# Eight unread products ahead of the ninth round's joins in a gated delta-rule scan

## The chip, the cores and the metric

The kernel runs on the 8 cores of one Trainium2 chip, four on each of its two dies. Time is device time in microseconds (us) of the slowest core, from one launch. A core has a matrix engine (TensorE; PE in the profile, PEld for its weight loads), a vector engine (VectorE, DVE), a scalar engine (ScalarE, ACT), GpSimd (POOL) and SyncE (SP), which here only issues DMAs. The engines run side by side and wait for one another through semaphores. Two of TensorE's clock levels matter here: the profile's granted clock of 1.00 is 2.4 GHz and 0.50 is 1.2 GHz.

## The reference

Two batches of 2048 rows of 128 numbers go through a chain of layers: a mixture of experts, softmax attention, the mixture again, a routed mixture, a gated delta-rule layer, and a last mixture. The change lies in the gated delta-rule layer. Its core is a recurrence over the rows, with a state S of 32 x 64 for each of four heads:

```python
def step(S, inp):
    q_t, k_t, v_t, g_t, b_t = inp
    S = S * jnp.exp(g_t)[..., None, None]
    kv = jnp.einsum('bhk,bhkv->bhv', k_t, S)
    delta = (v_t - kv) * b_t[..., None]
    S = S + k_t[..., :, None] * delta[..., None, :]
    o = jnp.einsum('bhk,bhkv->bhv', q_t, S)
    return (S, o)
```

## The kernel before

A core owns 512 rows and computes the scan over 2048 rows, with its own rows last. The scan is cut into 16 chunks of 128 rows, numbered 0 to 15; chunks 12 to 15 are the core's own. Inside a chunk the recurrence becomes a triangular system, so each chunk and head needs the inverse of a 128 x 128 lower triangular matrix. The kernel (`delta_scan`, from L2306) makes it in three steps.

1. The 32 x 32 blocks on the diagonal are inverted column by column, chunks 0 to 7 on VectorE and chunks 8 to 15 on GpSimd (`outer_product`, `subtract_outer`). The results (`sc_T_blocks`, and their transposes in the memory named `sc_L_blocks`) go out to `T_blocks` in DRAM, and SyncE brings them back into the ring buffers `sc_Tf` and `sc_TTf` in the layout the products need (`inverses`, L2485 to L2507): seven DMAs for each set of four chunks. Their arrival is counted in `T_loaded[set]`; `PLACED` is 7 * 16, all seven.
2. `joins32` (PE, L2892) joins blocks of 32 to blocks of 64, `joins64` (L2919) joins 64 to 128. Between their halves VectorE and ScalarE copy results from PSUM to SBUF.
3. `apply` (L2940, the matmul at L2951) multiplies the inverse with the right sides, `fold` (L2968), `give` (L2977) and `carry` (L2984) take the state from chunk to chunk. VectorE's `carry` (the tile `sc_carry`, L2760) is written once in a round for chunks 0 to 14.

TensorE's order is a loop of 26 rounds, t = 0 to 25 (L3035). Round t has the second step's products for chunks t - 2 and t - 3 (`joins64`), then for chunks t and t - 1 (`joins32`), then `apply` of chunk t - 4, `fold` of t - 5, `give` and `carry` of t - 6, and in the last rounds the outputs of the own chunks. So from round 8 on a round needs the blocks of chunk 8, and the VectorE instruction `sc_carry` of round t is that of chunk t - 5: chunk 2 in round 7, chunk 3 in round 8, chunk 14 in round 19. `joins32(ca, cb)` begins with the wait, ahead of everything else that it issues:

```python
if some(ca):
    pe.wait_ge(T_loaded[ca // SET], PLACED)
    if ca >= SET:
        pe.wait_ge(TTf_ready, ca - SET + 1)
```

`SET` is 4, so the wait is new to each fourth round: set 0 in round 0, set 1 in round 4, set 2 in round 8, set 3 in round 12. Sets 0 and 1 come from VectorE's inverses, sets 2 and 3 from GpSimd's.

`keep_busy(n, w)` (L3028) issues n products of a mask with w columns of `sc_gL`, one behind the other, into PSUM bank 7 (`UNREAD`); nothing reads that bank, and the products wait for nothing. The kernel before has seven of 512 columns ahead of round 0, one of 256 columns behind `joins64` in rounds 0 to 5, and one more behind `joins32` in rounds 0 to 4.

Of the kernel before, what the change touches and what calls it, by code (L numbers as in the profile page):

```python
# [13 lines left out]
P = 128  # L14
# [2291 lines left out]
def delta_scan(nc, ident, neg_half, psum, M):  # L2306
# [9 lines left out]
    with ExitStack() as ctx:  # L2316
# [59 lines left out]
        def own(c):  # L2376

            return OWN_FROM <= c < TILES

        def some(c):  # L2380

            return 0 <= c < TILES

        def carried(c):

            return 0 <= c < TILES - 1
# [17 lines left out]
        def x2(c):  # L2404

            return area(c % SET, 256, 32)

        def y2(c):

            return area(c % SET, 0, 32), area(c % SET, 128, 32)  # L2410
# [43 lines left out]
        def rows(n, size=BLOCK):  # L2454

            return slice(size * n, size * n + size)

        def flat(ap):

            return ap.rearrange("p a b -> p (a b)")  # L2460
# [48 lines left out]
        with nc.Block() as block:  # L2509
# [350 lines left out]
            def _(pe):  # L2860
# [31 lines left out]
                def joins32(ca, cb):  # L2892
# [7 lines that stand above are left out]
                    if some(cb):  # L2900
                        pe.wait_ge(X2_ready, cb + 1)
                        pe.wait_ge(X2b_ready, cb + 1)
                    for u in range(H):
                        if some(ca):
                            for n in (0, 2):
                                ins = mm(x2(ca)[rows(n + 1), u, :], Lt[rows(n), ca, u, rows(n + 1)],
                                         Tf[rows(n), ca % T_RING, u, 0:32], start=True, stop=True)
                            if u == H - 1:
                                ins.then_inc(x2_ready, 1)
                        if some(cb):  # L2910
                            (lower, upper), h = y2(cb), cb % T_RING
                            mm(lower[32:64, u, :], TTf[32:64, h, u, 32:64], X2[32:64, cb % SET, u, :], start=True, stop=True)
                            for n in (2, 0):
                                ins = mm(upper[rows(n), u, :], X2[rows(n + 1), cb % SET, u, :], TTf[rows(n + 1), h, u, rows(n + 1)],
                                         start=True, stop=True)
                            if u == H - 1:
                                ins.then_inc(y2_ready, 1)

                def joins64(ca, cb):  # L2919


                    if some(ca):
                        for done in (Tf_ready, TTa_ready, TTd_ready):

                            pe.wait_ge(done, ca + 1)
                    if some(cb):
                        pe.wait_ge(X3_ready, cb + 1)
                    for u in range(H):
                        if some(ca):
                            ins = mm(x3(ca)[64:128, u, :], Lt[0:64, ca, u, 64:128], Tf[0:64, ca % T_RING, u, :],  # L2930
                                     start=True, stop=True)
                            if u == H - 1:
                                ins.then_inc(x3_ready, 1)
                        if some(cb):
                            ins = mm(y3(cb)[0:64, u, :], X3[64:128, cb % SET, u, :], TTf[64:128, cb % T_RING, u, 64:128],
                                     start=True, stop=True)
                            if u == H - 1:
                                ins.then_inc(y3_ready, 1)

                def apply(c):  # L2940

                    pe.wait_ge(TTf_ready, c + 1)
                    if c < ACT_SIDES:
                        pe.wait_ge(scaled_a, c + 1)
                    else:
                        pe.wait_ge(scaled_r, c - ACT_SIDES + 1)
                    if c >= 2:

                        pe.wait_ge(carry_ready, c - 1)
                    for u in range(H):  # L2950
                        ins = mm(uw(c)[:, u, :], TTf[:, c % T_RING, u, :], R[:, c % RING, u, :], start=True, stop=True)  # L2951
                    ins.then_inc(u_ready, 1)

                def turn_keys(c):

                    pe.wait_ge(Wn_ready, c + 1)
                    nc.tensor.transpose(wt(c), flat(Wn[:, c % 2]), ident[:]).then_inc(wt_ready, 1)

                def fold(c):


                    pe.wait_ge(Wn_ready, c + 1)
                    pe.wait_ge(Us_ready, c + 1)
                    if c < ACT_SIDES:
                        pe.wait_ge(kt_a, c + 1)
                    else:
                        pe.wait_ge(kt_ready, c - ACT_SIDES + 1)
                    mm(folded(c), flat(Wn[:, c % 2]), M.k[:, c, :], start=True, stop=True).then_inc(fold_ready, 1)  # L2968

                def give(c):  # L2970


                    if c >= 1:

                        pe.wait_ge(S_ready, c)
                    for h in range(H):
                        mm(new_state(c)[rows(h), :], M.k[:, c, h * KD:(h + 1) * KD], Us[:, c % SET, h, :],  # L2977
                           start=True, stop=False, skip_group_check=True)

                def carry(c):  # L2980


                    pe.wait_ge(carry_ready, c + 1)
                    mm(new_state(c), A_[:, c % 2], state(c), start=False, stop=True, skip_group_check=True).then_inc(s_ready, 1)  # L2984

                def out_a(c):

                    pe.wait_ge(spread_ready, nth_own(c))
                    pe.wait_ge(WT_ready, nth_own(c))
                    mm(ws(c), WT[:, c - OWN_FROM, :], spread[:, c % 2], start=True, stop=True, skip_group_check=True)  # L2990
                    mm(out(c), QG[:, c - OWN_FROM, :], spread[:, c % 2], start=False, stop=False, skip_group_check=True)\
                        .then_inc(ws_ready, 1)

                def out_b(c):

                    pe.wait_ge(delta_ready, nth_own(c))
                    for h in range(H):
                        ins = mm(out(c)[:, h * VD:(h + 1) * VD], At[:, c - OWN_FROM, h, :],
                                 Dl[:, c % 2, h * VD:(h + 1) * VD], start=False, stop=True, skip_group_check=True)
                    ins.then_inc(o_ready, 1)  # L3000

                def turn_out(c):

                    pe.wait_ge(o2_ready, nth_own(c))
                    pe.wait_ge(sq_ready, nth_own(c))
                    for n in range(2):
                        ins = nc.tensor.transpose(psum[:, c % SET, n * P:(n + 1) * P], M.v[:, c, n * P:(n + 1) * P], ident[:])
                    ins.then_inc(ot_ready, 1)
# [19 lines left out]
                def keep_busy(n, w):  # L3028

                    for k in range(n):  # L3030
                        mm(psum[:, UNREAD, 0:w], M.after[:], flat(gL[:, 0])[:, 0:w], start=True, stop=True)
# [3 lines left out]
                for t in range(TILES + 10):  # L3035
                    joins64(t - 2, t - 3)
                    if t < 6:
                        keep_busy(1, 2 * P)
                    joins32(t, t - 1)
                    if t < 5:  # L3040
                        keep_busy(1, 2 * P)
                    if some(t - 4):
                        apply(t - 4)
                    if own(t - 5):
                        turn_keys(t - 5)
                    if carried(t - 5):
                        fold(t - 5)
                    if carried(t - 6):
                        give(t - 6)
                        carry(t - 6)  # L3050
                    if own(t - 6):
                        out_a(t - 6)
                    if own(t - 7):
                        out_b(t - 7)
                    if own(t - 9):
                        turn_out(t - 9)
                    if own(t - 10):
                        encode(t - 10)
# [322 lines left out]
```

## Time and profile before

| | us |
|---|---|
| time before, median of 3 runs | 846.01 |
| lowest and highest of the 3 | 840.38, 852.44 |
| the profiled execution's own time | 843.03 |
| its span, on core 6, the slowest | 841.3 |
| spans of the 8 cores | 827.1 to 841.3 |
| TensorE busy, core 6 | 602.2 (72%) |

The span is from the first to the last instruction of a core; the profiled execution's time is 1.7 us more. Times in the trace are us from the start of the core's own span. The columns of a timeline are start, duration, engine, line, operation, what it writes and reads, shape and count; in brackets stands how long the engine had been idle, and what ended that. Float32 matmuls have two records in the trace for one instruction.

### The profile page before, as it was taken

What the parts mean: (1) busy time and instruction counts of PE and PEld (TensorE: products, weight loads), DVE (VectorE), ACT (ScalarE), POOL (GpSimd) and SP (SyncE); (2) the same over time, 40 slices, a digit from 0 to 9 for tenths busy, and PEclk for the clock granted to TensorE, in tenths of its full rate; (3) what the DMA queues carried; (4) which work ended last, traced back from release to release, by engine and by line L of the source; (5) the groups of instructions that cost most, each with busy time, mean ns of one, the idle gap of its engine ahead of it and who ended that gap; (6) DMA issues with size and microseconds to landing.
All of it is one profiled execution on the core that took longest, in us unless ns stands there. A gap on an engine that the chain in (4) does not pass through costs nothing. (4 is left out here: it accounts for less than half of the span.)

```text
span 841.3 us, 12457 instructions; the slowest of 8 cores (827.1 to 841.3 us)
## 1 busy us (share of the span) xinstructions
PE 602.2 (72%) x3958; PEld 477.9 (57%) x3958; DVE 492.6 (59%) x1294; ACT 376.0 (45%) x941; POOL 301.3 (36%) x400
## 2 busy tenths in 40 slices
PE   1795789999679455999995643538616799944696
PEld 0674578888667333888884222323303588843585
DVE  3688666777468862445457476665592323344575
ACT  1264467666347201445442533613391433225574
POOL 2375211100069562500421742445538721034320
PEclk9987899999959655999998655757867955675887
DMA  3550000100000011211220100001214210042231
GB/s 89 139 172 14 2 26 26 39 2 0 2 4 3 2 38 57 80 57 54 76 61 23 44 7 0 1 0 20 44 39 95 73 25 3 1 139 61 26 46 42
DMA packets 63826, 34.27 MB, mean 41 GB/s; under 512 B 29450, under 2 KB 59538, under 8 KB 63506
## 3 DMA queue, kind: packets, MB, share of 16 engines
q1 hardware_dynamic: 59172, 28.46, 13.0%
q0 software_dynamic: 2048, 4.20, 1.8%
q10 hardware_dynamic: 2544, 0.83, 0.5%
q8 instruction: 34, 0.56, 0.3%
q14 instruction: 28, 0.23, 0.1%
HBM read 21.88 MB, written 11.58 MB: 40 GB/s over the span
## 5 line engine op out<-in xcount | busy, mean ns | idle before, releaser
L621 DVE TENSOR_TENSOR attn_pTl<-psum,expert_parts 128x512 fp32r<-128x512 f32 x64 | 42.3, 683 | 29.6 <-ACT expert_parts L724 29.6
L1184 POOL DMA_INDIRECT gd_k<-slot_out,kept_slot x32 | 31.6, 986 | 67.4 <-DMA slot_out<-moe_y 40.7
L714 ACT ACTIVATE gd_k<-psum,attn_neg_bias 128x512 f32<-128x512 f32 x64 | 43.1, 686 | 15.9 <-DVE attn_neg_bias L615 15.9
L724 ACT ACTIVATE expert_parts<-psum 128x512 fp32r<-128x512 f32 x64 | 37.1, 601 | 27.7 <-PE psum L793 27.3
L1407 DVE TENSOR_TENSOR moe_hl<-psum,moe_hh 128x512 fp32r<-128x512 f32 x46 | 31.7, 689 | 24.2 <-ACT moe_hh L1590 24.0
L1701 PE MATMUL psum<-expert_parts,moe_hh 128*128 x184 | 45.1, 322 | 0.6 <-DVE moe_hl L1407 0.6
L1503 POOL DMA_INDIRECT slot_rows<-gd_k,kept_slot x32 | 31.0, 969 | 37.7 <-DVE moe_y L1416 21.3
L481 ACT ACTIVATE mix_side<-psum,mix_coef 128x128 f32<-128x128 f32 x128 | 36.3, 371 | 14.9 <-PE psum L76 14.9
L611 DVE TENSOR_REDUCE attn_chunk_max<-psum 128x1 f32<-128x512 f32 x64 | 41.1, 680 | 2.7 <-PE psum L76 2.6
L1590 ACT ACTIVATE moe_hh<-psum 128x512 fp32r<-128x512 f32 x46 | 27.4, 597 | 32.6 <-PE psum L1689 32.6
L1703 PE MATMUL psum<-expert_parts,moe_hl 128*128 x184 | 40.9, 222 | 0.0
L793 PE MATMUL psum<-ident,gd_k 128*128 128x128 f32 x256 | 37.9, 278 | 3.2 <-DVE attn_pTl L621 2.8
L793 PEld LDWEIGHTS psum<-ident,gd_k 128*128 128x128 f32 x256 | 31.1, 143 | 11.3 <-issue 5.5
L397 DVE SCALAR_TENSOR_TENSOR X<-psum,mix_coef,X 128x128 f32<-128x128 f32 x128 | 35.0, 341 | 3.6 <-PE psum L76 3.3
L76 PE MATMUL psum<-expert_parts,attn_vh 128*128 128x256 f32 x128 | 36.7, 287 | 0.0
L1701 PEld LDWEIGHTS psum<-expert_parts,moe_hh 128*128 128x128 f32 x184 | 34.9, 190 | 2.8 <-issue 0.8
L1703 PEld LDWEIGHTS psum<-expert_parts,moe_hl 128*128 128x128 f32 x184 | 35.2, 191 | 2.0
L1689 PE MATMUL psum<-ident,moe_hf 128*128 128x128 f32 x184 | 30.1, 288 | 8.7 <-ACT moe_hf L1582 8.7
L1113 POOL TENSOR_TENSOR expert_parts<-attn_staged,expert_parts 128x512 fp32r<-128x512 f32 x8 | 10.3, 1290 | 70.8 <-ACT expert_parts L1107 70.8
L76 PE MATMUL psum<-attn_pTl,attn_vh 128*128 128x256 f32 x128 | 35.4, 277 | 0.0
L76 PE MATMUL psum<-expert_parts,attn_vl 128*128 128x256 f32 x128 | 35.4, 276 | 0.0
L76 PE MATMUL psum<-attn_kh,attn_qh 128*128 128x512 f32 x64 | 29.2, 456 | 8.0 <-ACT gd_k L714 6.3
(462 smaller groups left out, 1972.4 us busy)
## 6 DMA issues: line engine op xcount, KB each, us to landing
slot_rows<-mix_nothing SPq DMA_DIRECT2D x2, 1472.0 KB, 9.0
slot_out<-moe_y SPq DMA_DIRECT2D x46, 64.0 KB, 1.6
moe_xs<-slot_rows SPq DMA_DIRECT2D x10, 256.0 KB, 3.2
attn_staged<-in_L_ffn_w_dram SPq DMA_DIRECT2D x8, 256.0 KB, 2.7
gd_expert_w<-in_L_ffn_w_dram SPq DMA_DIRECT2D x2, 1024.0 KB, 7.2
gd_expert_w<-in_L_ffn_w_dram SPq DMA_DIRECT2D x8, 256.0 KB, 7.1
ffn_coef_rows<-coef_scratch SPq DMA_DIRECT2D x8, 256.0 KB, 7.7
X<-in_x_dram SPq DMA_DIRECT2D x4, 256.0 KB, 6.3
```

Of the source, the lines that this page charges most:

```text
L76: ins = pe_nc.tensor.matmul(out, a, b, start=(start and n == 0), stop=(stop and n == 2), skip_group_check=skip)
L397: ins = nc.vector.scalar_tensor_tensor(x, out(k, e), weight(g * GT + k, e), x, ALU.mult, ALU.add)
L481: nc.scalar.activation(side[:, k, e - E // 2, :], out(k, e), ACT.Copy, scale=weight(t, e))\
L611: ins = nc.vector.tensor_reduce(cmax[:, c:c + 1], psum[:, c, :], AX.X, ALU.max)
L621: nc.vector.tensor_tensor(turned(pTl, i, c), four(TB[c % 2]), turned(pTh, i, c).bitcast(F32), ALU.subtract)\
L714: nc.scalar.activation(prob[:, c * 512:(c + 1) * 512], psum[:, c, :], ACT.Exp, bias=nbias[:, i % 2:i % 2 + 1], scale=SCALE, accum_out=rsum ...
L724: nc.scalar.activation(turned(pTh, i, c), four(TB[c % 2]), ACT.Copy).then_inc(ph_ready, 1)
L793: ins = nc.tensor.transpose(psum[:, TB[c % 2], k * P:(k + 1) * P], prob[:, cols], ident[:])
L1184: self.nc.gpsimd.indirect_dma_start(self.gathered[:, t, k, :], None, self.A["slot_out"][h], bass.IndirectOffsetOnAxis(ap=self.kept.slot[:, ...
L1407: v.tensor_tensor(hl[:, n % 2, :], psum[:, TURN[n % 2], :], hh[:, n % 2, :].bitcast(F32), ALU.subtract)\
L1701: mm(psum[:, Y[n % 2], 0:2 * D], hh[:, n % 2, rows], parts.all[:, bass.ds(cols, 2 * D)], start=(c == 0), stop=(c == FC - 1), skip_group_ch ...
L1703: ins = mm(psum[:, Y[n % 2], 0:D], hl[:, n % 2, rows], parts.all[:, bass.ds(cols, D)], start=False, stop=(c == FC - 1), skip_group_check=True)
```

## The change

One call of `keep_busy` is added in TensorE's loop. In round 8, between `joins64` and `joins32`, it issues eight products of 512 columns.

```diff
                     joins64(t - 2, t - 3)
                     if t < 6:
                         keep_busy(1, 2 * P)
+                    if t == 8:
+                        keep_busy(8, 4 * P)
                     joins32(t, t - 1)
                     if t < 5:
                         keep_busy(1, 2 * P)
```

On TensorE, at the end of round 8's `joins64` (L2930 and L2935) and the beginning of its `joins32` (L2906, L2912), this is the piece of the instruction order that differs:

```order
 L2930 MATMUL psum<-sc_Tf,sc_Lt 64x64
 L2935 MATMUL psum<-sc_TTf,sc_X 64x64
+L3031 MATMUL psum<-sc_gL,gd_masks 128x512 x8
 L2906 MATMUL psum<-sc_Tf,sc_Lt 32x32 x2
 L2912 MATMUL psum<-sc_X,sc_TTf 32x32
```

Nothing else moves on TensorE, and the order of the other engines is as it was.

## Rows read from the trace of the kernel before

**Rows 1.** The page: the span, and TensorE's granted clock in 40 slices.
```profile
span 841.3 us, 12457 instructions; the slowest of 8 cores (827.1 to 841.3 us)
...
PEclk9987899999959655999998655757867955675887
```

**Rows 2.** Spans and mean clock by core.
```profile
core 1: 841.0 us, clock 0.806
...
core 6: 841.3 us, clock 0.789
```

**Rows 3.** Waits of TensorE, core 6, 640 to 730: total, times, longest.
```profile
PE psum L2906 <- DMA sc_TTf<-T_blocks: 6.6, 1, 6.6
```

**Rows 4.** Timeline of TensorE, core 6, around that wait.
```profile
667.57 0.22 PE L2935 MATMUL psum<-sc_TTf,sc_X 64*64 64x64 f32 x1
674.37 0.26 PE L2906 MATMUL psum<-sc_Tf,sc_Lt 32*32 32x32 f32 x2 [6.58 <-DMA sc_TTf<-T_blocks]
```

**Rows 5.** Windows, core 6: stretch, length, PE busy (records), granted clock, DMA share, GB/s.
```profile
668.00:670.00 2.00, 0.00 (x0) 1.00 0.24 38
670.00:672.00 2.00, 0.00 (x0) 0.51 0.77 121
```

**Rows 6.** Windows of 5 us, core 6, the same columns.
```profile
660.00:665.00 5.00, 5.00 (x138) 1.00 0.18 67
675.00:680.00 5.00, 5.00 (x80) 0.50 0.32 50
...
725.00:730.00 5.00, 5.00 (x25) 0.50 0.01 3
730.00:735.00 5.00, 5.00 (x45) 0.85 0.00 0
```

**Rows 7.** Timeline of VectorE, core 6: sc_carry of rounds 6, 7, 8, 15 and 19.
```profile
663.58 0.29 DVE L2760 TENSOR_TENSOR sc_carry<-psum,gd_masks 128x128 f32<-128x128 f32 x1 [0.69 <-PE psum L2968]
666.60 0.29 DVE L2760 TENSOR_TENSOR sc_carry<-psum,gd_masks 128x128 f32<-128x128 f32 x1 [0.68 <-PE psum L2968]
677.52 0.29 DVE L2760 TENSOR_TENSOR sc_carry<-psum,gd_masks 128x128 f32<-128x128 f32 x1 [1.80 <-PE psum L2968]
...
713.18 0.29 DVE L2760 TENSOR_TENSOR sc_carry<-psum,gd_masks 128x128 f32<-128x128 f32 x1 [1.81 <-PE psum L2968]
...
732.13 0.29 DVE L2760 TENSOR_TENSOR sc_carry<-psum,gd_masks 128x128 f32<-128x128 f32 x1 [1.42 <-PE psum L2968]
```

**Rows 8.** Timeline of TensorE, core 6: the last unread product before the wait.
```profile
658.64 0.70 PE L3031 MATMUL psum<-sc_gL,gd_masks 128*128 128x256 f32 x2
```

**Rows 9.** Windows, core 2, TensorE, after its joins.
```profile
736.00:738.00 2.00, 0.98 (x7) 1.00 0.00 0
```

**Rows 10.** Timeline of VectorE, core 4: sc_carry of rounds 17, 18 and 19.
```profile
718.61 0.29 DVE L2760 TENSOR_TENSOR sc_carry<-psum,gd_masks 128x128 f32<-128x128 f32 x1 [2.09 <-PE psum L2968]
721.22 0.29 DVE L2760 TENSOR_TENSOR sc_carry<-psum,gd_masks 128x128 f32<-128x128 f32 x1 [0.90 <-PE psum L2968]
723.95 0.29 DVE L2760 TENSOR_TENSOR sc_carry<-psum,gd_masks 128x128 f32<-128x128 f32 x1 [0.78 <-PE psum L2968]
```

**Rows 11.** Timeline of TensorE, core 6: unread products ahead of round 0.
```profile
638.25 8.90 PE L3031 MATMUL psum<-sc_gL,gd_masks 128*128 128x512 f32 x16 [21.94 <-DMA T_blocks<-sc_L_blocks]
```

**Rows 12.** Windows, core 6, in that stretch.
```profile
642.00:644.00 2.00, 2.00 (x6) 0.82 0.80 126
```

**Rows 13.** Timeline of VectorE, core 1: sc_carry of rounds 7 and 19.
```profile
674.85 0.29 DVE L2760 TENSOR_TENSOR sc_carry<-psum,gd_masks 128x128 f32<-128x128 f32 x1 [0.68 <-PE psum L2968]
738.18 0.29 DVE L2760 TENSOR_TENSOR sc_carry<-psum,gd_masks 128x128 f32<-128x128 f32 x1 [0.96 <-PE psum L2968]
```

**Rows 14.** Waits of TensorE, core 1, 655 to 690.
```profile
PE psum L2906 <- DMA sc_TTf<-T_blocks: 4.9, 1, 4.9
```

**Rows 15.** SyncE's queue, core 6: the last DMA of set 3 is issued.
```profile
675.09 0.49 SPq L2503 DMA_DIRECT2D sc_TTf<-T_blocks  x1
```

**Rows 16.** Windows, core 6, in the last mixture.
```profile
810.00:812.00 2.00, 2.00 (x9) 0.81 0.37 20
```

## The prediction

> **What bounds the kernel now.** I read the page first. Its line of clocks shows TensorE below its full clock in several stretches, and slices 33 and 34 of 40 (about 673 to 715 us) stand at 5, half speed [rows 1]. Then the cores: cores 1 and 6 end within 0.3 us of each other, so a gain has to come on both [rows 2]. Then TensorE's waits in the scan, where the change is: one wait of 6.6 us, for the DMA that brings the inverted blocks of chunks 8 to 11 [rows 3]. The timeline places it: round 8's `joins64` ends at 667.57 + 0.22 = 667.79, and `joins32` starts at 674.37 [rows 4]. Then the windows. The clock is still 1.00 from 668 to 670 and 0.51 on average from 670 to 672, so it fell at about 670.0, some 2.3 us after TensorE went idle [rows 5]. It is 0.50 from then until about 731 (the window 730 to 735 has 0.85, that is 1.5 us at half and 3.5 us at full speed), although TensorE is busy 5.00 us of every 5 [rows 6]. So the wait of 6.6 us is the small part. The large part is some 57 us of scan at half clock behind it.
>
> What half clock costs there is read from the one VectorE instruction that each round has, `sc_carry`. Between rounds 6 and 7, both at full clock, it comes after 666.60 - 663.58 = 3.02 us. From round 8 to round 15 it comes seven times in 713.18 - 677.52 = 35.66 us, 5.09 us a round [rows 7]. A round of the same content costs 2.07 us more at half clock. In both cases VectorE stood idle before it, waiting for TensorE's `fold` (0.68 and 1.81 us), so TensorE with its handovers sets the pace of the scan and VectorE has room.
>
> **The change part by part.** It adds eight products of 512 columns on TensorE and removes nothing. There is no DMA, no wait and no semaphore in them, and they write a bank that nobody reads. They stand ahead of the wait in `joins32`. Everything of round 8 behind that wait (the joins, `apply`, `fold`, `give`, `carry`) was held by it before, so nothing is delayed that could have gone, as long as the products end before the blocks are there.
>
> Their duration: the seven products ahead of round 0 and round 0's single one of 256 columns are in a row of 8.90 us (16 records, 7.5 products of 512 columns) from 638.25 [rows 11]. The window 642 to 644 has a mean clock of 0.82: half until about 642.72, full from there [rows 12]. That is 4.47 us at half and 4.43 us at full, worth 2.24 + 4.43 = 6.67 us at full clock, or 0.89 us for a product. Eight take 7.1 us at full clock. They would take 14.2 us at half clock; but they begin with the clock at 1.00, since the row of 668 to 670 is still at 1.00, before them was work, and they leave no idle stretch in which it could fall.
>
> So on core 6 TensorE is busy from 667.79 to about 674.9, and `joins32` starts 0.5 us later than it did. Set 3 does not become the next wait: its last DMA is issued by 675.6 [rows 15], and its predecessors of set 2, issued up to about 672.4, were there at 674.37; round 12 is due four rounds of 3.02 us later than 674.9, near 687. The SyncE queue and GpSimd see no change.
>
> The step that decides is whether the clock stays at 1.00 once the joins run again, since the rounds from 6 on have no unread products among them. The evidence for it: the last one before the wait ends at 658.64 + 0.70 = 659.34 [rows 8]. From there to 667.79, 8.4 us and almost three rounds, TensorE ran nothing but the scan's own products, and the clock was 1.00 in that time and 2.2 us beyond it [rows 5, 6]. Round 7 has the same products as rounds 8 to 15. In the own chunks' rounds the work is thinner still, and with TensorE busy for 0.98 us of 2.00 core 2 has 1.00 [rows 9]. The evidence against it: rounds 8 to 15 never raised the clock in 50 us, busy as they are [rows 6]. What does not raise a low clock need not drop a high one, and the 8.4 us are direct. I take it that the clock holds.
>
> The sum, from `sc_carry` of round 7 to that of round 19, core 6. Before: 732.13 - 666.60 = 65.5 us [rows 7]. After: rounds 8 to 16, nine at 3.02 = 27.2 us (round 16 lacks one half of the joins; I keep 3.02, at least 2.61); the eight products, 7.1 us; rounds 17 to 19 from core 4, whose clock rose earlier: 721.22 - 718.61 = 2.61 twice, and 723.95 - 721.22 = 2.73 [rows 10], 7.95 us. Together 42.2 us. Saved: 23.3 us, so 841.3 becomes 818.0. What follows round 19 ran at full clock before too and moves as a whole.
>
> Core 1 waits 4.9 us in round 8 [rows 14], not 6.6, so the same products cover less. Before: 738.18 - 674.85 = 63.3 us [rows 13]; after, again 42.2; saved 21.1, so 841.0 becomes 819.9, and core 1 is the slowest. With the 1.7 us around the span this is 821.6 us, against the profiled execution's 843.03: 21.4 us less. That execution lies 3.0 us under the median of 846.01, so by the median it is 824.6. I forecast 824.
>
> What the products add beyond the wait is bounded from both sides: nothing, if they end under it, and on core 1 14.2 - 4.9 = 9.3 us, if all ran at half clock. I take 7.1 - 4.9 = 2.2 us, as the row at full clock gives it; the far end is 7.1 us more and would make 824 into 831, the near end would make it 822.
>
> **The rivals.** *The clock falls in spite of the products, within round 8.* For it: the rounds at half clock are busy throughout and are not enough to lift it [rows 6], and on core 6 it fell 2.3 us after work stopped, with three rounds at full clock just behind it [rows 5]. Against it: the 8.4 us above. Then the rounds cost 5.09 us as before, and the products cost what they run past the wait: 0.5 us on core 6 and 2.2 us on core 1: 841.0 + 2.2 + 1.7 = 844.9 us, 848 by the median. This is the case that ends slower than before. It decides as soon as less than about one round (2.2 us lost against 2.07 us gained a round) stays at full clock.
>
> *The clock holds for some rounds and falls then.* The scan's rounds might be just under what holds it, and the dense products lift it for a while. After five rounds at full clock, seven are left at 5.09 or so: 7 x 2.07 = 14.5 us given back, 836 us by the profiled execution, 839 by the median. The 8.4 us speak against it, though they are only three rounds.
>
> *A third level of the clock.* In the last mixture core 6 has a granted clock of 0.81 while TensorE is busy without a break [rows 16]. Eight dense products on all cores of a die could call this up in the scan. A round has 3.02 us at 1.00 and 5.09 at 0.50, so 2.07 us of it scale with the clock and 0.95 do not: at 0.81 it takes 0.95 + 2.07 / 0.81 = 3.51. Nine rounds lose 4.4 us, rounds 17 to 19 about 1.4, the products 1.7: 7.5 us, 829 by the profiled execution and 832 by the median. Against it: the seven products ahead of round 0 were followed by 1.00 [rows 12 and 6].
>
> The Trainium skill's page "TensorE: Matmul & The Clock Gate", section "Part 1: The HAM clock gate", describes this level as a peak-current limit that takes a whole die to 13/16 of its clock once three of its cores run dense matmuls. Rows 16 agree with the level (0.81). By that rule the eight products would bring it in on a die whose cores reach round 8 together, which makes the 832 us above.
>
> *The change does nothing.* If the time in the scan were hidden behind another engine, a faster clock would buy nothing. VectorE's idle time before `sc_carry` excludes it: it shrinks with the clock, from 1.81 to 0.68 us, and does not reach zero [rows 7].
>
> **How the numbers follow.** The clock holds: 0.78, with its own range of 817 to 831 (core 1's sum by the profiled execution less what round 16 may save, up to the far price of the products). It falls at once: 0.11. It falls later: 0.05. The third level: 0.06. What a measurement of this kernel can tell from no change is about 2%, 829 to 863 us. The range of 816 to 835 holds the first case and the third level and leaves out 2 in 10. Faster by over 2%: the first case, less its part above 829, is 0.76. Within 2%: the falls and the third level, 0.21. Slower by over 2%: no case prices it; 0.03 for what I have not seen.
>
> **What would show it.** In the profile after, TensorE has no idle time before round 8's `joins32`, or under 1 us; eight products of 512 columns stand there for about 7 us; the granted clock is 1.00 from about 643 to the end of the scan on core 6; `sc_carry` comes every 3.0 us from round 8 to round 15; and its distance from round 7 to round 19 is near 42 us on every core. The prediction is wrong if the clock is 0.50 after round 8 (the products do not hold it, or the rounds do not), or if it is 1.00 and a round takes clearly more than 3.02 us, which would mean a handover or a late set of blocks that the slow clock hid.

## The result and the profile after

| | before | after |
|---|---|---|
| median, us | 844.66 (4 runs) | 821.79 (4 runs) |
| lowest and highest, us | 840.38, 852.44 | 818.51, 824.25 |
| profiled execution, us | 843.03 | 824.25 |

The ratio is 0.9717, with a 95% interval of 0.9634 to 0.9800. The forecast of 824 was 2.2 us too high. In some launches the cores of one die take over 1% longer than the other's at a lower mean clock, or the time is over 1.5% above the shortest of its kernel; the medians below leave these launches out, and the number of those left stands in brackets.

The spans of the profiled cores, and TensorE's granted clock in 40 slices of the page, are these (before: [rows 1, 2]):

```profile
core 1: 822.5 us, clock 0.829
...
core 6: 810.5 us, clock 0.836
```

```profile
PEclk9997999999959655789999755575777699985898
```

Slices 33 and 34 (658 to 699 us) now stand at 9, where they were 5. TensorE's timeline on core 1 shows what stands in round 8:

```profile
678.40 0.22 PE L2935 MATMUL psum<-sc_TTf,sc_X 64*64 64x64 f32 x1
678.55 7.13 PE L3031 MATMUL psum<-sc_gL,gd_masks 128*128 128x512 f32 x16
...
685.62 0.22 PE L2906 MATMUL psum<-sc_Tf,sc_Lt 32*32 32x32 f32 x2
```

The eight products (16 records) take 7.13 us, and `joins32` follows them without a bracket: no wait for the DMA is left, where there were 6.58 us on core 6 [rows 4] and 4.9 on core 1 [rows 14]. The windows of core 1 from the products on (length, TensorE busy, granted clock, DMA share, GB/s) answer to [rows 6]:

```profile
680.00:685.00 5.00, 5.00 (x13) 1.00 0.75 117
685.00:690.00 5.00, 5.00 (x126) 1.00 0.36 57
700.00:705.00 5.00, 5.00 (x141) 1.00 0.01 3
715.00:720.00 5.00, 5.00 (x54) 1.00 0.01 3
725.00:730.00 5.00, 3.79 (x29) 1.00 0.00 0
```

The clock is 1.00 to the end of the scan. `sc_carry` on VectorE, core 1, rounds 7, 8, 9, 15, 16 and 19, answers to [rows 7, 13]:

```profile
677.44 0.29 DVE L2760 TENSOR_TENSOR sc_carry<-psum,gd_masks 128x128 f32<-128x128 f32 x1 [0.68 <-PE psum L2968]
687.52 0.29 DVE L2760 TENSOR_TENSOR sc_carry<-psum,gd_masks 128x128 f32<-128x128 f32 x1 [0.69 <-PE psum L2968]
690.54 0.29 DVE L2760 TENSOR_TENSOR sc_carry<-psum,gd_masks 128x128 f32<-128x128 f32 x1 [0.68 <-PE psum L2968]
...
708.66 0.29 DVE L2760 TENSOR_TENSOR sc_carry<-psum,gd_masks 128x128 f32<-128x128 f32 x1 [0.68 <-PE psum L2968]
711.57 0.29 DVE L2760 TENSOR_TENSOR sc_carry<-psum,gd_masks 128x128 f32<-128x128 f32 x1 [0.89 <-PE psum L2968]
...
719.54 0.29 DVE L2760 TENSOR_TENSOR sc_carry<-psum,gd_masks 128x128 f32<-128x128 f32 x1 [0.78 <-PE psum L2968]
```

From round 7 to round 19 it is 719.54 - 677.44 = 42.1 us, where it was 738.18 - 674.85 = 63.3 us on this core. The other seven cores have 42.1 as well. Round 8 (from `sc_carry` of round 7 to that of round 8) takes 10.08 us, and rounds 9 to 15 take 3.02 each, as round 7 does.

### The profile page after: what moved, and what is told of

It is laid out like the page before. It is cut to its first block and busy times, and to the rows that moved or that the text cites. A ratio compares the mean times of both kernels' runs of the same rounds, so it can differ in the third digit from the quotient of the medians.

```text
span 822.5 us, 12489 instructions; the slowest of 8 cores (807.9 to 822.5 us)
## 1 busy us (share of the span) xinstructions
PE 580.1 (71%) x3974; PEld 454.9 (55%) x3974; DVE 494.8 (60%) x1294; ACT 376.4 (46%) x941; POOL 302.0 (37%) x400
## 5 line engine op out<-in xcount | busy, mean ns | idle before, releaser
L3031 PE MATMUL psum<-sc_gL,gd_masks 128*128 128x512 f32 (+1 forms) x52 | 22.8, 571 | 22.2 <-DMA T_blocks<-sc_L_blocks 22.2
L1113 POOL TENSOR_TENSOR expert_parts<-attn_staged,expert_parts 128x512 fp32r<-128x512 f32 x8 | 10.3, 1291 | 68.9 <-ACT expert_parts L1107 68.9
L1582 ACT ACTIVATE moe_hf<-psum 128x512 f32<-128x512 f32 x46 | 27.5, 599 | 17.2 <-PE psum L1673 13.7
```

## The experiments

The runs were made in three groups, each on a chip of its own together with the kernel before, which had 847.0 us (1) in the first, 844.6 us (6) in the second and 847.7 us (6) in the third. Several of these medians rest on one or two launches. So each run is read first by its trace, in the stretch that the change touches, and its time is only set beside that of its own group. Each diff is against the changed kernel, with lines between left out at `...`. "The stretch" below is `sc_carry` of round 7 to that of round 19, 42.1 us with the change.

### Four products instead of eight

```diff
                     if t == 8:
-                        keep_busy(8, 4 * P)
+                        keep_busy(4, 4 * P)
```

> Four products of 512 columns in round 8 instead of eight, about 3.5 us. The wait was 4.4 to 6.6 us by core in the trace of before, so TensorE stands idle for some 1 to 3 us before the blocks arrive. Theory (the products only bridge the idle time, and the rounds hold the clock by themselves): the clock stays at 1.00 on the cores where less than about 2 us are left idle, and falls only where it is nearer 3 us; core 1, the slowest, loses its overshoot of about 2 us, so 819 to 822 us, unless a core whose clock fell becomes the slowest (then about 840). Rival (what counts is the amount of dense work, not the gap): with half of it the clock is at 0.50 within round 8 or the next few rounds on all cores, and the time is 835 to 848 us.

Measured: launches of 821.8 and 833.6 us, a median of 827.7 (2), beside 847.0 (1) of before. The profiled launch took 856.55 us, is not in that median, and holds both outcomes. TensorE was left idle for 0.8 to 1.5 us on cores 0, 1, 2, 4 and 5, and their stretch was 39.5 to 40.2 us. On cores 3, 6 and 7 it was idle for 2.1 to 2.5 us, and the stretch was 60.6 to 65.4 us. Core 4, which held, in windows:

```profile
666.00:668.00 2.00, 2.00 (x6) 1.00 0.76 120
668.00:670.00 2.00, 0.78 (x2) 1.00 0.71 113
670.00:672.00 2.00, 1.72 (x50) 1.00 0.73 115
```

and core 6, which did not:

```profile
688.00:690.00 2.00, 2.00 (x6) 1.00 0.62 98
690.00:692.00 2.00, 0.18 (x1) 1.00 0.78 123
692.00:694.00 2.00, 1.31 (x43) 0.62 0.68 109
694.00:696.00 2.00, 2.00 (x17) 0.50 0.62 97
```

On core 6 TensorE stopped at 690.18, and the mean of 0.62 from 692 to 694 puts the fall at 692.5, 2.3 us later, as in the kernel before. With the same four products the clock held on five cores and fell on three, so the amount of dense work alone does not decide. The three that fell are the three with the longest gaps. This is also the clearest price of the clock: 0.6 to 1.8 us more of idle time cost a core 20 to 26 us.

### Sixteen products

```diff
                     if t == 8:
-                        keep_busy(8, 4 * P)
+                        keep_busy(16, 4 * P)
```

> Sixteen products in round 8 instead of eight. Theory: the surplus is all on the path, 8 x 0.88 us = 7.1 us more than with eight, so 829 us, round 8 to round 7 in sc_carry 17.1 us, and the clock 1.00 through the scan. Rival (a third level, 0.81, comes once cores of a die do dense products together): 0.81 shows in or behind the products, rounds of 3.5 us, and 835 us or more.

Measured: a median of 841.6 us (5); the stretch is 49.0 us on each core, 6.9 more than with eight. Core 3's `sc_carry` of rounds 7, 8 and 9:

```profile
685.99 0.29 DVE L2760 TENSOR_TENSOR sc_carry<-psum,gd_masks 128x128 f32<-128x128 f32 x1 [0.68 <-PE psum L2968]
702.94 0.29 DVE L2760 TENSOR_TENSOR sc_carry<-psum,gd_masks 128x128 f32<-128x128 f32 x1 [0.69 <-PE psum L2968]
705.96 0.29 DVE L2760 TENSOR_TENSOR sc_carry<-psum,gd_masks 128x128 f32<-128x128 f32 x1 [0.68 <-PE psum L2968]
```

Round 8 takes 16.95 us against 10.08: eight more products cost 6.87, or 0.86 us each, all on the path. The rounds stay at 3.02 us and core 3's clock at 1.00 through the 14 us of products and behind them, so no third level came into the scan. Counted from the start of each core's own span, the cores reached round 8 up to 24 us apart in this launch, so the changed kernel's own trace is the better test of all cores of a die at once: there cores 4 to 7 ran their eight products within 663 to 673 us, and rounds 9 to 15 took 3.02 us. How far apart the spans began no trace shows.

### The eight products behind the wait

```diff
+                    joins32(t, t - 1)
                     if t == 8:
                         keep_busy(8, 4 * P)
-                    joins32(t, t - 1)
```

> The same eight products, but behind round 8's joins32 and so behind the wait. The wait stays whole (4.4 to 6.6 us), the clock falls in it, and the products start at half clock. Theory (the gain is the clock of the rounds, not the wait): the products lift the clock again after some 4.5 us, as the seven ahead of round 0 did, take about 9.3 us in all, and the rounds 9 to 19 run at 3.02 us; against before, 23.8 us less for the rounds and 9.3 us more for the products, 14 us less: 830 us. Rival (a clock that fell in the wait does not come back for so short a burst): rounds of 5.09 us, 14 us more than before, 858 us.

Measured: a median of 835.9 us (2). The wait was whole (5.0 to 5.9 us), and the stretch 48.9 to 49.3 us. Core 6, TensorE in windows, from the wait on:

```profile
666.00:668.00 2.00, 0.00 (x0) 1.00 0.65 104
668.00:670.00 2.00, 0.00 (x0) 0.60 0.74 117
670.00:672.00 2.00, 1.34 (x41) 0.50 0.78 123
672.00:674.00 2.00, 2.00 (x4) 0.50 0.66 103
674.00:676.00 2.00, 2.00 (x5) 0.69 0.00 0
676.00:678.00 2.00, 2.00 (x6) 1.00 0.00 0
```

The clock falls in the wait, the products start at 671.28 at half clock, and it is back at about 675.2. They take 9.09 us there, and each of the rounds 9 to 15 takes 3.02 us. This separates wait and clock: with the whole wait back in place, and products that are slower and cover nothing, 14 us of the 21 on core 1 are still saved (a stretch of 48.9 us, against 63.3 before and 42.1 with the change). The larger part of the gain is the clock of the rounds.

### The same eight products on a sixteenth of the array

```diff
+                def keep_busy_small(n, w):
+                    for k in range(n):
+                        mm(psum[0:32, UNREAD, 0:w], M.after[0:32, 0:32], flat(gL[:, 0])[0:32, 0:w], start=True, stop=True)
...
                     if t == 8:
-                        keep_busy(8, 4 * P)
+                        keep_busy_small(8, 4 * P)
```

> Eight products of 512 columns in round 8, but of 32 rows by 32 columns of the array instead of 128 by 128 (other, smaller unread output). Their time and TensorE's busy share in the profile are the same, about 7 us. Theory as I put it in the prediction (no idle stretch, so the clock does not fall): 822 us, clock 1.00 through the scan. Rival (the clock follows how much of the array works, so a sixteenth of it counts as idle): the clock falls some 2 us after the products begin, they take up to 12 us, and the rounds 5.09 us: 846 to 852 us.

Measured: launches of 853.8 and 865.4 us, a median of 859.6 (2), beside 847.0 (1) of before; the whole gain is gone. Core 3, TensorE's windows and the merged products:

```profile
690.00:692.00 2.00, 2.00 (x33) 1.00 0.06 15
692.00:694.00 2.00, 2.00 (x6) 1.00 0.45 70
694.00:696.00 2.00, 2.00 (x5) 0.69 0.81 126
696.00:698.00 2.00, 2.00 (x3) 0.50 0.80 125
```

```profile
L3031 PE MATMUL psum<-sc_gL,gd_masks 32*32 32x512 f32 x16 | 11.0, 859 | 0.0
```

TensorE is busy for every 2.00 us of 2.00, and yet the clock fell at about 694.8, 2.9 us after the first small product. The products then ran at half speed (11.0 us), the rounds took 5.09 us, and the stretch was 66.5 to 69.6 us on the eight cores, where it was 60.1 to 65.5 before. My theory as the prediction had it, that without an idle stretch the clock cannot fall, is refuted: the rival was right. The clock did not follow what the profile calls busy; products on 32 rows and 32 columns of the array did not hold it, products with the full array did. Whether it is the rows, the columns or both no run separates.

### The changed kernel again, and six products

> The changed kernel once more, on the chip and beside the kernels of this group. Expected on every core: from sc_carry of round 7 to that of round 19 42.1 us, no idle time ahead of round 8's joins32, clock 1.00 through the scan; 2.8% under the kernel before.

Measured: a median of 822.1 us (2) beside 844.6 (6), ratio 0.9731 (0.9631 to 0.9831). The stretch is 42.1 us on all eight cores.

```diff
                     if t == 8:
-                        keep_busy(8, 4 * P)
+                        keep_busy(6, 4 * P)
```

> Six products in round 8 instead of eight, 5.2 us. The waits seen without products were 4.4 to 6.6 us, those with four products (3.4 us) 0.8 to 2.5 us more. So six leave 0 to 1.4 us idle; four left up to 1.5 us without a fall and fell from 2.1 us on. Theory: the clock stays at 1.00 on all cores, and the stretch from round 7 to round 19 is 40.4 to 41.8 us instead of 42.1; the time 0.3 to 1.7 us less than with eight, inside the noise. Rival (the margin is too thin): one core in eight has more than 2 us idle, falls to 0.50 and takes 23 us more.

Measured: a median of 825.6 us (4), ratio 0.9773 (0.9703 to 0.9844). The clock held on all cores, with 0 to 1.0 us of idle time left, and the stretch was 40.4 to 41.5 us. So six products give back 0.6 to 1.7 us of the 42.1 in the trace. On the two cores without idle time the blocks may have come earlier still, so there eight run past their arrival by 1.7 us or more. The times of the two kernels can't be told apart.

### Rounds 0 to 5 without their products

```diff
-                    if t < 6:
-                        keep_busy(1, 2 * P)
...
                     joins32(t, t - 1)
-                    if t < 5:
-                        keep_busy(1, 2 * P)
```

> The eight products of round 8 stay, the eleven of 256 columns in rounds 0 to 5 are gone. They take 0.43 us each, 4.7 us in all, if nothing hides them. Theory (the rounds hold the clock by themselves, as rounds 6 and 7 do): 4 to 5 us less than the changed kernel. Rival (rounds 0 to 3 have only products on 32 x 32 and 64 x 64 parts of the array, and by the run with small products such work does not hold the clock): it falls to 0.50 in rounds 1 to 4, the rounds up to 7 run at half clock, the eight products of round 8 begin at half clock and take 9 us, and the time is 5 to 12 us more than the changed kernel.

Measured: a median of 835.2 us (3), 13 us more than the 822.1 (2) of the changed kernel of the same group, where the rival had 5 to 12; the mechanism is the rival's, and the trace has 6.7 us of it. Core 0 in windows, rounds 0 to 2:

```profile
658.00:660.00 2.00, 1.33 (x57) 1.00 0.23 35
660.00:662.00 2.00, 1.21 (x48) 0.80 0.00 0
662.00:664.00 2.00, 1.53 (x56) 0.50 0.03 8
```

The first rounds have only products on 32 x 32 and 64 x 64 parts of the array, with gaps between them, and the clock fell at about 661.2. On seven of the eight cores it was still low in round 7, which took 5.1 us there. The eight products of round 8 then lifted it (round 8 took 13.2 us, the rounds behind it 3.02). From the start of the first unread product to round 19 core 0 took 727.14 - 650.00 = 77.1 us, against 723.36 - 652.97 = 70.4 in the changed kernel. On core 7 the clock held, and the stretch was 42.1 us: the same rounds do not have the same outcome on every core.

### Fewer products ahead of round 0, and the combinations

```diff
-                keep_busy(7, 4 * P)
+                keep_busy(5, 4 * P)
```

> Five products ahead of round 0 instead of seven; round 8 has its eight. Ahead of round 0 they run at half clock for about 4.5 us. Theory: five end after 4.5 + 2.2 = 6.7 us, past the rise of the clock, so the rounds begin 1.8 us earlier, and the time is up to 1.8 us less, unless the blocks of set 0, which land about 6.1 us after the products start, are then waited for. Rival (the clock rises later on some cores, up to 5.9 us were seen): rounds 0 and 1 at half clock there, some us more on that core, and no gain.

Measured: in the trace, what was expected: from the first unread product to round 19 core 1 took 711.40 - 642.48 = 68.9 us, against 732.30 - 661.76 = 70.5. On cores 4 and 5 the eight products no longer covered the wait, which left 0.6 and 0.3 us of idle time. The median was 832.3 us (2), beside 822.1 (2) of the changed kernel, so no gain shows in the times. In the two other launches, at 849.1 and 851.3 us, one core and three cores were some 25 us longer than the rest at a lower mean clock (0.774 to 0.779); in the launch of which there is a trace none was. The kernel before has launches with such cores too (0.770 to 0.778 at 850.0 us), and what lowered the clock there no trace shows.

Five ahead of round 0 and six in round 8:

```diff
-                keep_busy(7, 4 * P)
+                keep_busy(5, 4 * P)
...
-                        keep_busy(8, 4 * P)
+                        keep_busy(6, 4 * P)
```

> Five products ahead of round 0 and six in round 8. By the two runs before, five save 1.6 us between the start of the products and round 0's copy, and six save 0.6 to 1.7 us in round 8, with the clock at 1.00 in both. Theory: 2.2 to 3.3 us under the changed kernel in the trace (sc_carry of round 7 to round 19 40.4 to 41.5 us on every core), 820 us, not to be told from 822 by the times. Rival: with both margins thinner the clock falls on at least one core, which then takes over 60 us for that stretch.

Measured: a median of 839.7 us (2 of 12 launches) beside 847.7 (6) of before, ratio 0.9941 (0.9814 to 1.0068); all 12 launches have a median of 848.0, all 17 of before 854.1. The rival was right. Seven cores kept their clock and took 68.1 to 69.0 us from the first product to round 19 (core 1: 714.71 - 646.34 = 68.4), against 70.4 to 71.1 in the changed kernel of the second group. That is less of a gain than expected, as their wait had grown: their stretch was 40.9 to 42.2 us, not 40.4 to 41.5. Core 3 lost its clock in a gap of 2.3 us:

```profile
672.00:674.00 2.00, 2.00 (x6) 1.00 0.65 102
674.00:676.00 2.00, 0.38 (x1) 1.00 0.81 126
676.00:678.00 2.00, 1.34 (x43) 0.64 0.81 126
678.00:680.00 2.00, 2.00 (x17) 0.50 0.67 105
```

It took 734.79 - 641.06 = 93.7 us. Six products left 0 to 1.0 us of idle time behind seven at the start, and 0.4 to 2.3 us behind five. The rounds came earlier and GpSimd's blocks did not keep up: counted from the first unread product, round 7's `sc_carry` came 28.2 to 28.9 us later with seven and 26.5 to 27.2 with five, some 1.7 us sooner, and the end of the wait 35.2 to 36.0 us later with seven and 34.2 to 35.6 with five, some 1 us sooner.

The same with the five products behind `joins32` in rounds 0 to 4 gone as well:

```diff
                     joins32(t, t - 1)
-                    if t < 5:
-                        keep_busy(1, 2 * P)
```

> As the run beside it, and of the eleven products of 256 columns in rounds 0 to 5 only the six behind joins64 are left; the five behind joins32 go. Without all eleven the clock fell in rounds 0 to 5 on all cores but one or all of them. Theory (how much of the array works in a stretch decides, and half of that filling is too thin): the clock falls on some cores in rounds 1 to 5, rounds 6 and 7 take 4.1 and 5.1 us there, the six products of round 8 begin at half clock and the time is 5 us or more over its neighbour. Rival (half is enough): 2.1 us less than its neighbour.

Measured: a median of 827.0 us (4) beside 847.7 (6), ratio 0.9727 (0.9638 to 0.9816). The clock fell in rounds 0 to 5 on all eight cores, as in the theory. On cores 0, 1, 2, 4 and 5 it stayed low through round 7, and the stretch from the first product to round 19 was long (core 0: 730.43 - 652.72 = 77.7 us). But the time is 12.7 us under its neighbour's, not 5 over it, so my expectation missed. On these five cores the slow rounds ahead of round 8 used up the time in which the neighbour waited, and six products from half clock last longer (6.4 to 6.6 us, not 5.4), so no wait was left. On cores 3, 6 and 7 the clock came back in round 5, within 0.2 us of the end of that round's one product of 256 columns. Core 6:

```profile
656.00:658.00 2.00, 2.00 (x19) 0.50 0.00 0
658.00:660.00 2.00, 2.00 (x51) 0.95 0.00 0
```

The same instructions did not bring it back on the other five, and what decides that stays open. Core 3 then had no wait either. Cores 6 and 7 had one, and lost the clock again in round 8. So two cores fell in this trace where one did in the neighbour's, and no trace shows why the median is the lower one. Core 6 fell after a gap of only 1.4 us:

```profile
671.00:673.00 2.00, 1.08 (x3) 1.00 0.68 107
673.00:675.00 2.00, 1.52 (x49) 1.00 0.84 132
675.00:677.00 2.00, 2.00 (x27) 0.57 0.34 52
```

There the clock fell at about 675.3, when the joins had been running again for 1.8 us, and core 7 fell after a gap of 1.2 us. In the run with four products a gap of 1.5 us was survived, and in the run before this one gaps of 1.5 to 1.7 us on three cores. So between 1.2 and 1.7 us the length of the gap alone does not decide; what else does, no run separates. No core whose gap in round 8 was 1.1 us or less fell there.

## Why the prediction was right, and where its reasons were not

**The wait costs the clock, and the clock costs the rounds.** Shown by the run with the products behind the wait (wait kept, clock restored, two thirds of the gain kept) and by the four products, where with one program the three cores with the longest gaps fell and five did not.

**Eight products take 7.1 us.** 7.13 us in the timeline and 10.08 - 3.02 = 7.06 in the round. A further one costs 0.86 us, not the 0.89 of the estimate: four, six and eight took 3.70, 5.42 and 7.13 us, so a row of them has about 0.3 us that do not grow with their number, and the estimate spread these over its 7.5 products.

**They leave no idle stretch in which the clock could fall.** The outcome was right, the reason was not enough. The small products left no idle stretch either, and the clock fell 2.9 us into them. The step should have said that products on the full array hold the clock. The rows ahead of round 0 show that they raised it [rows 11, 12].

**The rounds from 6 on hold the clock by themselves.** Right behind the eight products: 1.00 on core 1 from 680 to 730. My second reason for it, that thinner work held it as well [rows 9], was luckier than it was sound: the bare rounds 0 to 2 were busier (1.21 to 1.53 us of 2.00) and dropped it. The 8.4 us of rounds without unread products [rows 8, 6] were the evidence that bore weight. They are no full guarantee: cores 6 and 7 of the last run dropped the clock in these rounds behind gaps of 1.4 and 1.2 us.

**The sum of 42.2 us.** Measured 42.1 on every core: nine rounds of 3.02 were eight and one of 711.57 - 708.66 = 2.91 (round 16, for which I kept 3.02), and rounds 17 to 19 took 719.54 - 711.57 = 7.97 us against 7.95.

**Core 1 ends last, at a span of 819.9.** It ended last at 822.5. Its round 7 came at 677.44 instead of 674.85, 2.6 us later, which is all of the difference: behind round 19 it took 822.5 - 719.54 = 103.0 us, before 841.0 - 738.18 = 102.8. Core 6 ended at 810.5, not 818.0: 2.6 us come from an earlier round 7 (664.03), and 4.8 us from the part behind the scan, 810.5 - 706.13 = 104.4 us against 841.3 - 732.13 = 109.2 before. The granted clock behind the scan was higher: 0.91, 0.83 and 0.95 from 746 to 766, to 786 and to 810, where the stretches 772 to 792, to 812 and to 841 had 0.80, 0.78 and 0.80 before. The prediction let that part move as a whole, at its old length; what raised the clock there no run shows.

**The 824 itself is closer than its terms.** The sum gave 821.6 us for the profiled execution, which took 824.25, and the forecast added 3.0 us to come from there to a median, which came out 2.5 us below the profiled execution. The two misses have opposite signs and partly cancel, and that much is luck. The median before is 844.66 us with the fourth launch, not the 846.01 from which the forecast set out.

**What the products run past the wait.** I had 0.5 us on core 6 and 2.2 on core 1. The changed kernel can't show it, as no wait is left. By the run with six it is 0.6 to 1.7 us or more (0.8 on core 6, 1.1 on core 1). By the run with four, on whose cores the wait left 0.8 to 2.5 us behind four products fewer, or 3.43 us, it is 0.9 to 2.7 us (2.3 on core 1).

**The rivals.** A fall in spite of the products and a late fall did not come in any of the 16 core traces of the changed kernel. The third level did not come into the scan. That the time would be hidden anyway is excluded by the 21.2 us that core 1's stretch lost.

## What to carry to other kernels

Look for waits behind which the granted clock stays low for long: the wait may be 6 us and the rounds after it 20 us dearer, and work that nobody reads is worth its time there. Fill the gap with products on the full array, and size them for the longest wait that any core has: two products too many cost at most 1.7 us, two too few cost a core 20 us or more, and the slowest core sets the time. When something ahead of such a gap becomes faster, the gap grows, so the filling has to be sized again.

## What the runs showed of the hardware

TensorE can be busy by the profile for 2.00 us of every 2.00 and still lose its clock: eight products of 512 columns on 32 x 32 of the array, from 1.00 to 0.50 after 2.9 us. The same number of columns on 128 x 128 held 1.00 for 7 us, and sixteen of them for 14 us, without the level of 0.81 that the last mixture has [rows 16]. Rounds 8 to 15 left the clock where they found it: at 0.50 before, with 5.09 us a round [rows 6, 7], and at 1.00 behind the eight products, with 3.02.

The Trainium skill's page "TensorE: Matmul & The Clock Gate", section "Why this matters for your kernels", advises against idle gaps of more than about 3 us between bursts of matmuls. The runs here ask for less: with gaps of 2.1 to 2.5 us the clock fell on every core that had one (four cores in two runs), and in one run on two cores with gaps of 1.2 and 1.4 us, while seven cores of other runs kept it with gaps of 1.2 to 1.7 us.
